# Edge steps of one 128-edge chunk, four steps to a group, in a graph-attention and expert kernel

## The diff under test

`SUB` goes from 2 to 1, so a step covers 128 edges and not 256; `GROUP` goes from 2 to 4, so a group still has four chunks, but each is a step with a sum of its own. `STEPS` goes from 1015 to 1406, the padded groups `NG` from 512 to 352, the steps with padding from 1024 to 1408, and the chunks from 2048 to 1408. Sums of even steps and of odd steps form two chains that alternate. `OWN` is empty: GpSimd makes two of four one-hots in every group. Three tiles of V are split behind the loop (22 turns of 16 groups for 25 tiles), and the first gather from `adj` waits for the stores of the last group, where it waited for those of group 440. The tables of the edge prologue are re-laid out for 11 blocks of 128 steps in place of 8 of 128 steps with two chunks (not shown).

```diff
@@ -24,7 +24,7 @@
 NT = N // TILE
 KH = D // P
 CHUNK = 128
-SUB = 2
+SUB = 1
 PC = 8
 PP = 98
 EROW = PC * CHUNK
@@ -35,7 +35,7 @@
 WIN = 5
 NW = N // WIN
 STEPS = -(-E // SPAN) + NW - 1
-GROUP = 2
+GROUP = 4
 GC = GROUP * SUB
 LOADG = 8
 BODY = 2 * LOADG
@@ -468,7 +469,8 @@
             return bank[j % 2 + 4 * (j % STAGES // 2)]
-        OWN = (3, 7)
+        OWN = ()
+        HALF = GC // 2
         def pool_groups(j, i):
@@ -702,7 +706,7 @@
                     return
                 wait_from(pool, prod_done, g - STAGES + 1)
                 pool.sem_inc(pool_mark, 1)
-                for k in range(SUB, GC):
+                for k in range(HALF, GC):
                     c = j % LOADG * GC + k
                     ins = nc.gpsimd.tensor_scalar(Xs[:, j % STAGES, k, :], iota_row[:, 0:TILE], held[:, h, c:c + 1], None,
                                                   ALU.is_equal)
@@ -735,18 +738,15 @@
             pool.wait_ge(params_in, 16 * len(params))
             pool.wait_ge(vs_ready, NT)
             pool_turn(0, True)
-            with pool.Fori(1, NT) as i:
+            with pool.Fori(1, TURNS - 1) as i:
                 pool_turn(i, True)
-            with pool.Fori(NT, TURNS - 1) as i:
-                pool_turn(i, False)
-            pool_turn(TURNS - 1, False)
+            pool_turn(TURNS - 1, True)
             pool.wait_ge(q_stored[0], 16 * (NT // 2 + 1))
             pool.wait_ge(q_stored[1], 16 * (NT // 2))
-            last_group = 2 * TILE // WIN + NS - 2
-            assert last_group < NG
+            last_group = NG - 1
             early_rows = (last_group + 1) * GROUP * WIN
             for q in range(STAGES):
                 pool.wait_ge(stored[q], 32 * (last_group // RING + 1))
@@ -776,7 +776,9 @@
             fetch(0, 0, 0)
             fetch(1, 1, 0)
-            pool.wait_ge(sums_ready, NG)
+            for t in range(TURNS, NT):
+                for step in range(len(V_AT)):
+                    value_parts(step, t)
             gather_step(1, 1, 0)
             gather_step(2, 0, 1)
             with pool.Fori(1, NT // 2 - 1) as i:
@@ -1229,20 +1236,13 @@
                 V_.tensor_tensor(q_lo[:, s, :, :], qT[:, s, :, :], q_hi[:, s, :, :].bitcast(F32), ALU.subtract).then_inc(q_split, 1)
-            def one_hot(g, s, k, j):
-                own = j % LOADG in OWN
-                if k and not own:
-                    return
-                cols = slice(k * SUB, (k + 1) * SUB)
-                ins = V_.tensor_tensor(Xs[:, s, cols, :], iota_row[:, 0:TILE].unsqueeze(1).to_broadcast([P, SUB, TILE]),
-                                       code_tab[:, bass.ds(g * GC + k * SUB, SUB)].unsqueeze(2).to_broadcast([P, SUB, TILE]),
-                                       ALU.is_equal)
-                if k == GROUP - 1 or not own:
-                    ins.then_inc(x_ready, 1)
+            def one_hot(g, s):
+                V_.tensor_tensor(Xs[:, s, 0:HALF, :], iota_row[:, 0:TILE].unsqueeze(1).to_broadcast([P, HALF, TILE]),
+                                 code_tab[:, bass.ds(g * GC, HALF)].unsqueeze(2).to_broadcast([P, HALF, TILE]),
+                                 ALU.is_equal).then_inc(x_ready, 1)
             for g in range(STAGES - 1):
-                for k in range(GROUP):
-                    one_hot(g, g, k, g)
+                one_hot(g, g)
             def sums(g, j, i):
                 q, r = j % STAGES, j % RING
@@ -1251,24 +1251,28 @@
                 if j % 2 == 0:
                     wait_from(dve, stored[r // 2], 32 * ((BODY // RING) * i + j // RING))
                 for k in range(GROUP):
-                    first = isinstance(g, int) and g == 0
+                    first = isinstance(g, int) and g == 0 and k < 2
                     last = isinstance(g, int) and g == NG - 1
                     if not first:
-                        dve.wait_ge(sums_ready if k else sum_ord, g)
-                    prev = stage[0:TILE, (r - 1) % RING, k, :]
+                        if k == 1:
+                            dve.wait_ge(sums_ready, g)
+                        else:
+                            dve.wait_ge(sum_ord, g * (GROUP - 1) + (k - 1 if k else 0))
+                    prev = stage[0:TILE, r, k - 2, :] if k >= 2 else stage[0:TILE, (r - 1) % RING, GROUP - 2 + k, :]
                     ps = product_bank(j)[0:TILE, k * LO:(k + 1) * LO]
                     if first:
                         ins = V_.tensor_copy(stage[0:TILE, r, k, :], ps)
                     else:
                         ins = V_.scalar_tensor_tensor(stage[0:TILE, r, k, :], prev,
                                                       keep_tab[0:TILE, bass.ds(g * GROUP + k, 1)], ps, ALU.mult, ALU.add)
-                    ins.then_inc(sum_ord if k == 0 or last else sums_ready, 1)
-                    if not (isinstance(i, int) and i == TURNS - 1 and j > BODY - STAGES):
-                        one_hot(g + STAGES - 1, (q - 1) % STAGES, k, j + STAGES - 1)
+                    ins.then_inc(sum_ord if k < GROUP - 1 or last else sums_ready, 1)
+                    if k == 1 and not (isinstance(i, int) and i == TURNS - 1 and j > BODY - STAGES):
+                        one_hot(g + STAGES - 1, (q - 1) % STAGES)
                 if last:
-                    dve.wait_ge(sum_ord, NG + 1)
-                    V_.scalar_tensor_tensor(stage[0:TILE, r, 1, :], stage[0:TILE, r, 0, :], keep_tab[0:TILE, SLOTS:SLOTS + 1],
-                                            stage[0:TILE, r, 1, :], ALU.mult, ALU.add).then_inc(sums_ready, 1)
+                    dve.wait_ge(sum_ord, NG * (GROUP - 1) + 1)
+                    V_.scalar_tensor_tensor(stage[0:TILE, r, GROUP - 1, :], stage[0:TILE, r, GROUP - 2, :],
+                                            keep_tab[0:TILE, SLOTS:SLOTS + 1], stage[0:TILE, r, GROUP - 1, :],
+                                            ALU.mult, ALU.add).then_inc(sums_ready, 1)
             turns(dve, sums)
@@ -1636,7 +1645,7 @@
                 if j % LOADG not in OWN:
                     pe.wait_ge(pool_x_ready, pool_groups(j, i) + 1)
                 for k in range(GC):
-                    if k == SUB and not (isinstance(i, int) and i == TURNS - 1 and j >= BODY - DIST_AHEAD):
+                    if k == HALF and not (isinstance(i, int) and i == TURNS - 1 and j >= BODY - DIST_AHEAD):
                         distances((j + DIST_AHEAD) % BODY, i + 1 + (j + DIST_AHEAD) // BODY)
                     o = product_bank(j)[0:TILE, k // SUB * LO:(k // SUB + 1) * LO]
                     ins = mm(o, Xs[:, j % STAGES, k, :], Ys[:, j % STAGES, k, :], start=(k % SUB == 0), stop=(k % SUB == SUB - 1))
```

More of the change, by code:

```diff
@@ L184, in gnn_moe @@
         assert SBLK * SUB * TABW <= edges_only
-        cmp_o = view(4 * P)
-        s_row, o_row, iota_c = view(4 * P), view(4 * P), view(4 * P)
-        cmp_s, s_row, o_row, iota_c = (v[:, 0:NS] for v in (cmp_o, s_row, o_row, iota_c))
+        cmp_o = view(NS)
+        span_rows = view(2 * NS)
+        cmp_s, s_row, o_row = cmp_o, span_rows[:, 0:NS], span_rows[:, NS:2 * NS]
+        iota_c = o_row
         diag_flat = view(SBLK * P)
@@ L192, in gnn_moe @@
         diag_c, diag_e = s_diag.rearrange("p (b e) -> p b e", b=PS), e_diag.rearrange("p (b e) -> p b e", b=4)
-        c_row = view(SLOTS)
+        c_row = span_rows[:, 0:SLOTS]
         code_tab, nval_tab = (tables[:, i * SLOTS * SUB:(i + 1) * SLOTS * SUB] for i in range(2))
@@ L213, in gnn_moe @@
         sums_end = at[0]
-        assert at[0] <= SBLK * SUB * TABW
-        at[0] = SBLK * SUB * TABW
+        assert at[0] >= SBLK * SUB * TABW
         dist_rows = view(LOADG * CHUNK).bitcast(BF16).rearrange("p (s c) -> p s c", s=2)
@@ L222, in gnn_moe @@
         assert at[0] <= sums_end
-        at[0] = sums_end
         Z = view(2 * ROW).rearrange("p (s c) -> p s c", s=2)
-        assert at[0] >= step_end
         A_sb = view(2 * ROW).rearrange("p (s c) -> p s c", s=2)
@@ L305, in gnn_moe @@
         bank = [ctx.enter_context(nc.psum_tensor(f"bank{i}", [P, 512], F32)) for i in range(8)]
+        ends_ps, peaks_ps = bank[1][:, 0:2 * PP], bank[1][:, 2 * PP:4 * PP]
+        COUNT_PS = ((0, 4, bank[0][:, :]), (4, 4, bank[1][:, :]), (8, 3, bank[0][:, 0:384]))
         XLOADS = 5
@@ L320, in gnn_moe @@
             "code_set", "idx_set", "rel_set", "tabT_done", "tab_set", "keep_set"))
-        slot_in = [sem(f"slot_in{b}") for b in range(SBLK)]
+        slot_in = [sem(f"slot_in{b}") for b in range(ES)]
         last_set, spread_ps, arow_set = (sem(n) for n in ("last_set", "spread_ps", "arow_set"))
@@ L352, in gnn_moe @@
         y_got = [sem(f"y_got{i}") for i in range(3)]
+        bank_read = sem("bank_read")
         p_split, v_split, skip_set = sem("p_split"), sem("v_split"), sem("skip_set")
-        EDGE_ROWS = 16 * SUB
+        EDGE_ROWS = [16 * SUB * len(range(b, SBLK, ES)) for b in range(ES)]
         NWB = NW // TILE
@@ L373, in gnn_moe @@
         V_PARTS = [slice(i * NT // 5 * D, (i + 1) * NT // 5 * D) for i in range(5)]
```

(44 more changed lines are left out.)

## What the kernel has to compute

```python
scores = jnp.sum(q[dst] * k[src], axis=-1) * scale + (edge_weight[:, None] @ we + be)[:, 0]
seg_max = jax.ops.segment_max(scores, dst, num_segments=n)
exp_s = jnp.exp(scores - seg_max[dst])
denom = jax.ops.segment_sum(exp_s, dst, num_segments=n)
out = jax.ops.segment_sum(v[src] * (exp_s / jnp.maximum(denom[dst], 1e-12))[:, None], dst, num_segments=n)
x = layer_norm(x + out + linear(x, ws, bs), g1, b1)
x = layer_norm(x + linear(jax.nn.gelu(linear(x, w_ff1, b_ff1)), w_ff2, b_ff2), g2, b2)
...
idx = jnp.argmax(xf @ router_w.T + router_b, axis=-1)   # then relu(relu(xf W1[idx] + b1) W2[idx] + b2)
```

## Where the time went without the edit

| what | before |
|---|---|
| median time | 1571.44 us |
| the profiled execution's own time | 1574.23 us |
| its span in the profile | 1572.5 us |
| TensorE busy, share of the span | 91% |
| VectorE busy | 76% |
| ScalarE busy | 58% |
| GpSimd busy | 52% |
| mean DMA rate | 112 GB/s |
| instructions L1263 / L1237 / L707 | 1022 / 640 / 768 |
| first distances of the loop (L1626) | at 138.7 us |
| last sum of the loop (L1270) | at 712.9 us |

### Profiler output for the unedited kernel

How to read it: one execution, slowest core, us unless ns; L and a number is a source line. 1 busy time by engine, 2 the same in 40 slices (tenths; PEclk the granted TensorE clock), 3 DMA queues, 4 the chain that set the end, 5 groups by cost and what they waited for, 6 DMA issues and landing times.

```text
span 1572.5 us, 41769 instructions
## 1 busy us (share of the span) xinstructions
PE 1436.9 (91%) x9862; PEld 1264.1 (80%) x9862; DVE 1189.5 (76%) x3470; ACT 919.0 (58%) x2928; POOL 825.1 (52%) x1250
## 2 busy tenths in 40 slices
PE   5979999999999999994999999999999889955876
PEld 5967999999999999993788888888888779943544
DVE  7655999999999999995778777777878759983222
ACT  3647999999999999992433334443333335510111
POOL 1044999999999998881111111111112017734554
PEclk9989999999999999996999999999999989967888
DMA  8372444444444444447222222222222431116663
GB/s 201 83 210 80 116 118 115 118 115 116 117 117 117 114 120 118 122 121 175 89 92 93 92 92 94 101 101 101 91 91 92 104 82 53 59 53 166 181 185 89
DMA packets 229887, 176.68 MB, mean 112 GB/s; under 512 B 46214, under 2 KB 221950, under 8 KB 226613
## 3 DMA queue, kind: packets, MB, share of 16 engines
q1 hardware_dynamic: 198892, 105.88, 27.7%
q0 software_dynamic: 16544, 57.40, 10.5%
q10 hardware_dynamic: 14400, 12.83, 2.6%
HBM read 88.47 MB, written 91.72 MB: 115 GB/s over the span
## 4 chain that ended last, share of the span: by engine, by line
PE 55%; POOL 18%; issue 13%; DMA 6%; DVE 4%; another core or an unknown queue 2%; POOLq 1%; ACT 1%; ACTq 0%; DVEq 0%
POOL arena L707 15%; PE bank L1690 13%; PE bank L1672 13%; PE bank L1642 6%; PE bank L1656 4%; PE bank L1722 3%; DMA arena<-adj,gidx 3%; PE bank L1563 3%; PE bank L1730 3%; DMA arena<-rows_dram,arena 2%; PE bank L1626 2%; PE bank L1568 1%; PE bank L1570 1%; PE bank L1546 1%
## 5 line engine op out<-in xcount | busy, mean ns | idle before, releaser
L926 ACT ACTIVATE arena<-bank,tables 128x128 f32<-128x128 f32 x2048 | 559.4, 373 | 12.5 <-PE bank L1626 12.0
L1642 PEld LDWEIGHTS bank<-arena 128*125 128x125 f32 x4096 | 532.3, 188 | 30.9 <-POOL arena L707 9.1
L1642 PE MATMUL bank<-arena 128*125 128x128 f32 x4096 | 540.3, 274 | 5.7 <-POOL arena L707 4.9
L707 POOL TENSOR_SCALAR arena<-iota_row,held 128x125 f32<-128x125 f32 x768 | 504.2, 673 | 16.3 <-PE bank L1642 12.1
L1263 DVE SCALAR_TENSOR_TENSOR arena<-arena,tables,bank 125x128 f32<-125x128 f32 x1022 | 339.8, 340 | 49.4 <-PE bank L1642 35.9
L1237 DVE TENSOR_TENSOR arena<-iota_row,tables 128x250 f32<-128x250 f32 x640 | 282.1, 441 | 9.1 <-issue 9.0
L950 ACT CAST p_hi<-bank 125x500 fp32r<-125x500 f32 (+1 forms) x175 | 92.6, 530 | 288.4 <-PE bank L1656 288.4
L759 POOL COPY gidx<-arow 125x1 uint32 (+1 forms) x25 | 34.7, 1389 | 395.1 <-DVE wk_sb L1318 395.1
L1690 PE MATMUL bank<-v_parts,p_hi 125*125 125x512 f32 x625 | 228.2, 397 | 2.2 <-DVE p_lo L1290 2.2
L1626 PE MATMUL bank<-dist_rhs,arena 128*128 128x512 bf16 x512 | 193.7, 379 | 0.9 <-issue 0.9
L1690 PE MATMUL bank<-v_parts,p_lo 125*125 125x256 f32 x625 | 182.8, 299 | 0.0
(11 more groups left out here) (266 smaller groups left out, 1934.2 us busy)
## 6 DMA issues: line engine op xcount, KB each, us to landing
adj<-arena SPq DMA_DIRECT2D x256, 224.0 KB
adj<-arena SPq DMA_DIRECT2D x256, 26.0 KB
q_dram<-arena ACTq DMA_DIRECT2D x25, 253.0 KB
wq_sb<-q_dram SPq DMA_DIRECT2D x25, 125.0 KB, 5.6
arena<-q_dram SPq DMA_DIRECT2D x25, 125.0 KB
rows_dram<-tables SPq DMA_DIRECT2D x25, 125.0 KB
rows_dram<-kT SPq DMA_DIRECT2D x25, 125.0 KB
arena<-term_rows SPq DMA_DIRECT2D x192, 8.0 KB
```

The costliest lines, as they stand in the source:

```text
L707: ins = nc.gpsimd.tensor_scalar(Xs[:, j % STAGES, k, :], iota_row[:, 0:TILE], held[:, h, c:c + 1], None, ALU.is_equal)
L926: ins = nc.scalar.activation(Ys[:, q, k, :], dist_bank(j)[:, k * LO:(k + 1) * LO], ACT.Relu, scale=nval_tab[:, bass.ds(i, 1)])
L1642: ins = mm(o, Xs[:, j % STAGES, k, :], Ys[:, j % STAGES, k, :], start=(k % SUB == 0), stop=(k % SUB == SUB - 1))
```

## Expected

The prediction took GpSimd and VectorE, nearly level, to bound the edge loop at 1.50 us a group. It summed 1571 - 46 (loop) + 8 (later first gather) = 1533 us, with a range of 1511 to 1563 us.

## On the chip

Run time went down by 2.6%.

The changed kernel takes 1530.49 us (median of 4 runs, 1527.6 to 1533.33) against 1570.89 us before (median of 4, 1568.41 to 1574.55). The ratio is 0.9737, with a 95% interval of 0.9699 to 0.9776: 2.6% faster. The profiled execution's span is 1529.7 us, against 1572.5 us.

The account below looks back on a forecast made before the run.

Parts of the forecast that it names:

- The loop's mechanism: Edge loop: one-chunk steps pad less, removing 160 of 512 groups; 352 x 1.50 = 528 us against 574 us.
- Where the change acts, and that TensorE and ScalarE stop being the limit: Edge loop, 138.7 to 713.3 us: four engines nearly full; TensorE and ScalarE keep the same work a group.
- GpSimd at 1.46 us a group, from 1.125 us plus half a one-hot of 0.665 us: Edge loop: GpSimd gets half a one-hot more in every group, 1.125 + 0.33 = 1.46 us.
- VectorE at 1.43 us a group: Edge loop: VectorE has four sums and one one-hot, 3 x 0.28 + 0.59 = 1.43 us a group.
- 1.50 us a group, since the two nearly level engines wait on each other: Edge loop: GpSimd and VectorE wait on each other through TensorE; 1.50 us a group, 46 us less in all.
- The prologue changes by a few us either way: Prologue, before the edge loop: a change of a few us either way, with no term in the sum.
- 8 us given back at the end of the loop, for a gather that waits for the last stores: Loop's end: the first gather from adj is issued some 8 us later relative to the end, all on the path.
- The stores at about 175 GB/s and a DMA share of 0.7 still fit: Edge loop: stores grow from 1024 to 1408 x 64 KB, about 175 GB/s at about 0.7, which should fit.
- The strongest way to a slower end, 1.65 us a group by mutual slowing or by the stores: Edge loop: 1.65 us a group, loop 581 us, kernel 1586 us; chance 0.09 of slower by over 0.3%.

## Afterwards

### Why the prediction was right, and which of its terms were not

The kernel became 2.6% faster, 1530.49 us where 1533 us were predicted in a range of 1511 to 1563 us. The main cause is that one-chunk steps pad less: the edge loop has 352 groups and not 512, and a group grew only from 1.12 to 1.43 us, so the loop shrank from 574.6 to 505.5 us. With the shorter steps and VectorE still making all the one-hots of two groups in eight, the kernel took 1542.54 us, 0.978 of the kernel before on the same chip. The loop's mechanism was right, but that the total came within 3 us is luck: the loop gave 23 us more than was summed, and 15.2 us of that went in the prologue, which the sum had at nothing.

- *Where the change acts, and that TensorE and ScalarE stop being the limit.* Right. In 150 us of the loop they fell from 148 and 146 us busy to 136 and 120 us, while GpSimd stayed at 150 and VectorE rose to 147.
- *GpSimd at 1.46 us a group, from 1.125 us plus half a one-hot of 0.665 us.* Right to 0.03 us. The kernel before, with only GpSimd's share raised to two one-hots in every group, shows what GpSimd needs, as VectorE was busy for only 241 of 360 us there: 1.43 us a group while V is being split. Its one-hots took 0.646 us in the changed kernel. On two-chunk steps this part alone made the kernel 9% slower (1718.15 us), since all 512 groups pay for it.
- *VectorE at 1.43 us a group.* Too long by 0.07 us. Sums follow each other at 0.26 us; the 0.28 us that went into the sum had been read from four sums in 1.17 us at the very end of the loop, and in a steady group four take 1.11 us. With V split behind the loop the changed kernel reached 1.37 us a group, with VectorE full.
- *1.50 us a group, since the two nearly level engines wait on each other.* This is the mis-sized term of the sum. The group took 1.43 us, the need of the slower engine with nothing on top, and VectorE idled only 6.7 us in 360. That the buffers, four groups deep, are what keeps the two from waiting on each other is likely but not shown, as no run changed their depth. The loop took 505.5 us where 528 us had been summed, so it gave 69 us and not 46 us.
- *The prologue changes by a few us either way.* This step failed: the loop began 15.2 us later. VectorE's counting of windows became twice as wide and took 16 us more, and TensorE stood 20.2 us at one matmul for it. With that matmul moved behind later node tiles the loop began 9.1 us earlier. `SUB` sets the width of these comparisons (98 rows of 4 steps are 392 columns before, 98 rows of 8 are 784 now), and the durations of these instructions stood in the trace before; the prediction put no sum to them.
- *8 us given back at the end of the loop, for a gather that waits for the last stores.* Right in kind and size: the stretch from the last sum to the first guarded scores grew from 27.5 to 36.3 us, and the issue of the gather moved by 8.1 us, from 2.9 us ahead of the loop's end to 5.2 us behind it. With the gather issued 1.7 us ahead of the end again, the stretch took 23.0 us.
- *The stores at about 175 GB/s and a DMA share of 0.7 still fit.* Right: 181 GB/s at 0.73, and no wait of VectorE for a slot of the sums' ring.
- *The strongest way to a slower end, 1.65 us a group by mutual slowing or by the stores.* It did not come. The mutual slowing is real but is already inside the 1.43 us: GpSimd's one-hots took 0.646 us in the mean and 0.590 us at the shortest, 0.11 us a group.

### What to carry to other kernels

When a loop is padded, count its trips first: here 31% fewer groups paid for 27% longer ones. Work out for each engine what one trip needs, and take the largest; here, with buffers four trips deep, nothing had to be added for interplay. The engine one below the largest tells how much relieving the first is worth (here 0.06 us of 1.43). Then follow the changed constants out of the loop: a size that halves the step doubled the width of every comparison in the setup, and the condition that released the first consumer of the loop's output moved from an early group to the last.

### What the runs showed of the hardware

GpSimd and VectorE slow each other in some instructions and not in others. These are durations over the whole loop of the changed kernel (min/median/max ns, for GpSimd's one-hots, VectorE's sums and VectorE's one-hots):

```profile
L711 POOL TENSOR_SCALAR arena<-iota_row,held x704: 590/603/920, 154.0 to 655.9; 128x125 f32<-128x125 f32 x176
...
L1266 DVE SCALAR_TENSOR_TENSOR arena<-arena,tables,bank x1406: 332/342/353, 157.8 to 658.7; 125x128 f32<-125x128 f32 x176
...
L1240 DVE TENSOR_TENSOR arena<-iota_row,tables x352: 406/415/617, 148.3 to 654.9; 128x250 f32<-128x250 f32 x176
```

1406 sums, which read one operand from PSUM and one from SBUF, lie within 21 ns of each other. The one-hots of both engines, whose operands all lie in SBUF, stretch by up to 56% (0.590 to 0.920 us) and 52% (0.406 to 0.617 us). The Trainium skill, page "SBUF — State Buffer", section "Who interferes with whom", says that a VectorE instruction with two SBUF inputs contends with a GpSimd instruction that reads SBUF, and one with at most one SBUF input (outside its two-port modes) does not; these rows agree.

The effect can be larger. In the prologue of the changed kernel GpSimd issued an indirect DMA and then ran two memsets beside VectorE's work (timeline, VectorE's lines first):

```profile
114.76 3.41 DVE L1202 TENSOR_SCALAR arena<-arena,win_col 125x125 f32<-125x125 f32 x5
115.73 2.44 DVE L1061 TENSOR_SCALAR pmod<-win_col 128x1 f32<-128x1 f32 x1
118.23 0.15 DVE L1062 TENSOR_SCALAR pmod<-pmod 128x1 f32<-128x1 f32 x1
...
115.33 0.94 POOL L678 DMA_INDIRECT arena<-edge_tab,cidx  x1 [0.30 <-issue]
116.27 1.82 POOL L682 MEMSET arena<- 128x2048 bf16 x1
118.15 1.79 POOL L684 MEMSET arena<- 8x2048 bf16 x1
```

Before the change no memset ran beside the same five instructions of the first line:

```profile
97.78 1.14 DVE L1198 TENSOR_SCALAR arena<-arena,win_col 125x125 f32<-125x125 f32 x5
```

Here the fifth alone took 2.63 us, from 115.54 to 118.17 us, and ended 0.08 us behind the first memset (118.09 us). The instruction of the second line, one element in each partition, began behind it and ended with it: its 2.44 us, where it took 0.14 us before the change, are time in the queue behind the held one as much as its own. The next small ones ran in their usual 0.15 us beside the second memset. In the kernel with the row numbers moved, the five met both memsets:

```profile
115.54 4.96 DVE L1202 TENSOR_SCALAR arena<-arena,win_col 125x125 f32<-125x125 f32 x5
...
118.59 1.83 POOL L684 MEMSET arena<- 8x2048 bf16 x1
```

They ended at 120.50 us, 0.08 us behind the end of the second. The same happened in the kernels with VectorE's share of the one-hots put back and with V split behind the loop, 4.96 us each, and these two began the loop 2.5 us later than the changed kernel. The Trainium skill, page "SBUF — State Buffer", section "Who interferes with whom", also says that VectorE in a two-port mode contends with GpSimd, that `tensor_scalar` can enter such a mode, and that whoever issues first gets the shared ports for the whole instruction while the other blocks fully. An end within 0.1 us behind that of a memset, in each of these traces, fits that. Not shown is in which mode these instructions ran, and in the changed kernel the fifth began 0.73 us ahead of the memset, beside the issue of the indirect DMA, so that a part of its wait may be for that one; no run here moved either alone. It lay on the path: the matmul that TensorE waited for 20.2 us needs these five instructions.
